# Expert numbers read nine units at a time, and a loop turn of 16 units, in a routed expert stage

### Which function is being tuned?

```python
# x = x + _L1_ffn_ref(_layernorm(x), router_w, w1, b1, w2, b2), 8 experts, top 2
logits = tokens @ router_w.T
probs = softmax(logits)
rw, re = top_k(probs, 2)
rw = rw / max(rw.sum(-1), 1e-12)
combine = zeros((N, E)).at[arange(N)[:, None], re].set(rw)
out = tokens
for e in range(E):
    h = gelu(tokens @ w1[e] + b1[e])
    y = h @ w2[e] + b2[e]
    out = out + combine[:, e:e + 1] * y
```

### What was edited?

Before, TensorE reads the two expert numbers of the next unit in every unit, and once more the two of the first unit of each turn. After, it reads the numbers of nine units (18 numbers) in every eighth unit, behind the transposes of the hidden values, and takes all products of these units from the registers. The loop turn of all engines becomes 16 units; the rings keep 8 buffers, so slots are `u % U`, and the values waited for are recomputed. The part with whole turns in front of the switch to the second table, the turn with the switch and the rest are cut anew. SyncE still reads the two row numbers of each unit one unit at a time.

```diff
-        TURNS_C = UNITS // U
+        LONG = 2 * U
...
         def over_units(eng, unit, second=lambda: None):
             with eng.Fori(0, MIXED) as j:
-                for u in range(U):
+                for u in range(LONG):
                     unit(j, u, 0)
...
-            with eng.Fori(MIXED + 1, TURNS_C - 1) as j:
-                for u in range(U):
+            with eng.Fori(MIXED + 1, LAST) as j:
+                for u in range(LONG):
                     unit(j, u, 1)
-            for u in range(U):
-                unit(TURNS_C - 1, u, 1)
+            for u in range(UNITS - LAST * LONG):
+                unit(LAST, u, 1)
...
+        def slot_rows(t, u):
+
+            return t * (LONG // U * UT * 16) + (u // U + 1) * (UT * 16)
...
-                for i, row in enumerate(loaded(mybir.EngineType.SP, tab_i, t * (U * UT) + u * UT, UT, E1 * CAP + (E1 - 1) * P)):
-                    sp.dma_start(g[u][:, i, :], routed[r][bass.ds(row, P), :]).then_inc(g_loaded[u], 16)
+                for i, row in enumerate(loaded(mybir.EngineType.SP, tab_i, t * (LONG * UT) + u * UT, UT, E1 * CAP + (E1 - 1) * P)):
+                    sp.dma_start(g[u % U][:, i, :], routed[r][bass.ds(row, P), :]).then_inc(g_loaded[u % U], 16)
...
-            def experts_of(t, u):
-                return loaded(mybir.EngineType.PE, tab_i, t * (U * UT) + (TILES + u * UT), UT, E1 - 1)
+            def experts_from(t, u):
+                units = U + 1 if not isinstance(t, int) else min(U + 1, UNITS - t * LONG - u)
+                return loaded(mybir.EngineType.PE, tab_i, t * (LONG * UT) + (TILES + u * UT), units * UT, E1 - 1)
...
             def unit(t, u, r):
-                mine = held_experts[0] if u else experts_of(t, 0)
                 hidden_turned(t, u)
+                at = u % U * UT
+                if at == 0:
+                    held_experts[0] = experts_from(t, u)
                 if comes(t, u, 1):
-                    held_experts[0] = experts_of(*in_turn(t, u, 1))
-                    first_product(t, u, 1, held_experts[0])
+                    first_product(t, u, 1, held_experts[0][at + UT:at + 2 * UT])
                 if comes(t, u, 2):
                     rows_turned(t, u, 2)
-                second_product(t, u, mine)
+                second_product(t, u, held_experts[0][at:at + UT])
```

More of the change, by code:

```diff
@@ L316, in starts @@
             return n[2] + 1 < PAIRS if n[1] == 0 else True
-        MIXED = HALF_UNIT // U
+        MIXED, LAST = HALF_UNIT // LONG, UNITS // LONG
+        SPLIT_AT = HALF_UNIT - MIXED * LONG
         def over_units(eng, unit, second=lambda: None):
             with eng.Fori(0, MIXED) as j:
-                for u in range(U):
+                for u in range(LONG):
                     unit(j, u, 0)
-            for u in range(HALF_UNIT - MIXED * U):
+            for u in range(SPLIT_AT):
                 unit(MIXED, u, 0)
             second()
-            for u in range(HALF_UNIT - MIXED * U, U):
+            for u in range(SPLIT_AT, LONG):
                 unit(MIXED, u, 1)
-            with eng.Fori(MIXED + 1, TURNS_C - 1) as j:
-                for u in range(U):
+            with eng.Fori(MIXED + 1, LAST) as j:
+                for u in range(LONG):
                     unit(j, u, 1)
-            for u in range(U):
-                unit(TURNS_C - 1, u, 1)
+            for u in range(UNITS - LAST * LONG):
+                unit(LAST, u, 1)
         def unit_of(t, u, later=0):
-            return t * U + (u + later)
+            return t * LONG + (u + later)
         def in_turn(t, u, later):
-            return t + (u + later) // U, (u + later) % U
+            return t + (u + later) // LONG, (u + later) % LONG
         def comes(t, u, later):
-            return u + later < U or not isinstance(t, int) or t < TURNS_C - 1
+            return not isinstance(t, int) or t * LONG + u + later < UNITS
+        def slot_rows(t, u):
+            return t * (LONG // U * UT * 16) + (u // U + 1) * (UT * 16)
         @block.sync
@@ L432, in load_unit @@
             def load_unit(t, u, r):
-                sp.wait_ge(slot_used, t * U + (u + 1))
+                sp.wait_ge(slot_used, t * LONG + (u + 1))
                 hold(sp)
-                for i, row in enumerate(loaded(mybir.EngineType.SP, tab_i, t * (U * UT) + u * UT, UT, E1 * CAP + (E1 - 1) * P)):
-                    sp.dma_start(g[u][:, i, :], routed[r][bass.ds(row, P), :]).then_inc(g_loaded[u], 16)
+                for i, row in enumerate(loaded(mybir.EngineType.SP, tab_i, t * (LONG * UT) + u * UT, UT, E1 * CAP + (E1 - 1) * P)):
+                    sp.dma_start(g[u % U][:, i, :], routed[r][bass.ds(row, P), :]).then_inc(g_loaded[u % U], 16)
             sp.wait_ge(table_ready, 1)
@@ L440, in _ @@
             for u in range(U):
-                sp.wait_ge(returned[u], (TURNS_C + 1) * UT * 16)
+                sp.wait_ge(returned[u], (UNITS // U + 1) * UT * 16)
         @block.scalar
@@ L634, in weighted @@
                 act.wait_ge(sel_ready, n + 1)
-                act.wait_ge(returned[u], t * (UT * 16) + UT * 16)
+                act.wait_ge(returned[u % U], slot_rows(t, u))
                 for i in range(UT):
-                    ins = nc.scalar.activation(ysb[u][:, i, :], ps[6 + v][:, i * D:(i + 1) * D], ACT.Copy, scale=wsel[u][:, i, 0:1])
+                    ins = nc.scalar.activation(ysb[u % U][:, i, :], ps[6 + v][:, i * D:(i + 1) * D], ACT.Copy, scale=wsel[u % U][:, i, 0:1])
                 ins.then_inc(y_ready, 1)
@@ L1039, in select @@
                 n = unit_of(t, u)
-                dve.wait_ge(returned[u], t * (UT * 16) + UT * 16)
-                V.tensor_copy(isel[u][:, :, 0:1], g[u][:, :, D + 2:D + 3])
-                V.tensor_copy(wsel[u][:, :, 0:1], g[u][:, :, D + r:D + r + 1]).then_inc(sel_ready, 1)
+                q = u % U
+                dve.wait_ge(returned[q], slot_rows(t, u))
+                V.tensor_copy(isel[q][:, :, 0:1], g[q][:, :, D + 2:D + 3])
+                V.tensor_copy(wsel[q][:, :, 0:1], g[q][:, :, D + r:D + r + 1]).then_inc(sel_ready, 1)
                 dve.wait_ge(sel_ready, n + 1)
@@ L1126, in send_back @@
                 for i in range(UT):
-                    G.indirect_dma_start(out=out, out_offset=bass.IndirectOffsetOnAxis(ap=isel[u][:, i, 0:1], axis=0),
-                                         in_=ysb[u][:, i, :], in_offset=None, bounds_check=TOK - 1, oob_is_err=False,
-                                         compute_op=ALU.add).then_inc(returned[u], 16)
+                    G.indirect_dma_start(out=out, out_offset=bass.IndirectOffsetOnAxis(ap=isel[u % U][:, i, 0:1], axis=0),
+                                         in_=ysb[u % U][:, i, :], in_offset=None, bounds_check=TOK - 1, oob_is_err=False,
+                                         compute_op=ALU.add).then_inc(returned[u % U], 16)
             def all_returned():
                 for u in range(U):
-                    turns = MIXED + (1 if u < HALF_UNIT - MIXED * U else 0)
+                    turns = HALF_UNIT // U + (1 if u < HALF_UNIT % U else 0)
                     pool.wait_ge(returned[u], (turns + 1) * UT * 16)
@@ L1375, in rows_turned @@
                 tt, uu = in_turn(t, u, later)
-                pe.wait_ge(g_loaded[uu], tt * (UT * 16) + UT * 16)
-                turned(uu % V2, lambda i, k: g[uu][:, i, k * P:(k + 1) * P], rows_full)
+                pe.wait_ge(g_loaded[uu % U], slot_rows(tt, uu))
+                turned(uu % V2, lambda i, k: g[uu % U][:, i, k * P:(k + 1) * P], rows_full)
             def first_product(t, u, later, experts):
@@ L1410, in _ @@
             rows_turned(0, 0, 1)
-            first_product(0, 0, 0, experts_of(0, 0))
+            first_product(0, 0, 0, loaded(mybir.EngineType.PE, tab_i, TILES, UT, E1 - 1))
             over_units(pe, unit)
```

### Where does the old version spend its time?

How to read it: one execution, slowest core, us unless ns; L and a number is a source line. 1 busy time by engine, 2 the same in 40 slices (tenths; PEclk the granted TensorE clock), 3 DMA queues, 4 the chain that set the end, 5 groups by cost and what they waited for, 6 DMA issues and landing times. The chain is left out here.

```text
span 2319.0 us, 48590 instructions
## 1 busy us (share of the span) xinstructions
PE 2098.7 (91%) x14913; PEld 1913.6 (83%) x14914; DVE 1385.5 (60%) x4431; ACT 1260.0 (54%) x2742; POOL 1125.9 (49%) x959
## 2 busy tenths in 40 slices
PE   3999999999999999999999999995599999999997
PEld 2888888888888888888888888884589898989897
DVE  5577767777677776777767777665533333333332
ACT  3466655666556565556555566544245455545454
POOL 2134354444444435444345443535366666666666
PEclk9899999999999999999999999997799999999999
DMA  4001122111211112211112111113566666566664
GB/s 142 23 28 47 47 72 68 47 47 48 75 64 47 48 47 72 68 47 47 48 56 83 47 47 47 53 40 128 135 109 106 111 105 110 100 109 109 106 106 60
DMA packets 155373, 167.84 MB, mean 72 GB/s; under 512 B 19290, under 2 KB 146848, under 8 KB 155170
## 3 DMA queue, kind: packets, MB, share of 16 engines
q0 software_dynamic: 51776, 67.69, 16.3%
q1 hardware_dynamic: 101828, 96.57, 14.8%
q10 hardware_dynamic: 1568, 1.09, 0.2%
HBM read 76.57 MB, written 90.80 MB: 72 GB/s over the span
## 5 line engine op out<-in xcount | busy, mean ns | idle before, releaser
L1127 POOL DMA_INDIRECT out<-ysb,isel x272 | 421.9, 1551 | 255.9 <-ACT ysb L637 194.5
L1072 POOL TENSOR_TENSOR rs<-vp,minus_half 128x4 f32<-128x4 f32 (+1 forms) x128 | 170.6, 1333 | 760.6 <-DVE vp L686 613.9
L1091 POOL DMA_INDIRECT routed<-pay,idx x256 | 250.1, 977 | 77.1 <-issue 73.5
L1036 DVE TENSOR_TENSOR hTl<-bank,hTh 128x512 fp32r<-128x512 f32 x136 | 94.0, 691 | 241.4 <-ACT hTh L629 241.4
L664 DVE SCALAR_TENSOR_TENSOR hl<-bank,hh 128x512 fp32r<-128x512 f32 x192 | 130.5, 680 | 167.1 <-ACT hh L454 166.8
L1031 DVE TENSOR_TENSOR gTl<-bank,gTh 128x512 fp32r<-128x512 f32 x136 | 94.0, 691 | 209.4 <-ACT gTh L619 209.4
L1367 PE MATMUL bank<-b1r,ones_r 128*128 x544 | 179.9, 331 | 27.6 <-issue 23.6
L637 ACT ACTIVATE ysb<-bank,wsel 128x256 f32<-128x256 f32 x272 | 114.1, 470 | 145.2 <-PE bank L1158 144.1
L454 ACT ACTIVATE hh<-bank 128x512 fp32r<-128x512 f32 x192 | 115.0, 599 | 119.1 <-PE bank L1158 118.6
L677 DVE BATCH_NORM_STATS2 st<-x 128x6 f32<-128x256 f32 x512 | 177.4, 407 | 1.4 <-DMA x<-in_x 1.3
L624 ACT ACTIVATE hf<-bank 128x512 f32<-128x512 f32 x136 | 81.3, 598 | 170.8 <-PE bank L1158 169.9
(11 more groups left out here) (244 smaller groups left out, 7229.5 us busy)
## 6 DMA issues: line engine op xcount, KB each, us to landing
g<-routed SPq DMA_DIRECT2D x272, 130.0 KB, 2.6
out<-xo SPq DMA_DIRECT2D x32, 512.0 KB, 3.4
adj<-in_adj SPq DMA_DIRECT2D x31, 512.0 KB, 6.8
x<-in_x SPq DMA_DIRECT2D x31, 512.0 KB, 5.5
out<-ysb,isel POOLq DMA_INDIRECT x272, 3.9
routed<-cst SPq DMA_DIRECT2D x32, 130.0 KB, 2.4
routed<-pay,idx POOLq DMA_INDIRECT x256
mstage<-in_w SPq DMA_DIRECT2D x16, 256.0 KB, 5.6
```

What stands on the lines that cost most here:

```text
L1072: G.tensor_tensor(rs[q][:, 0:cols], vp[q][:, 0:cols], minus_half[:, 0:cols], ALU.pow).then_inc(pow_ready[q], 1)
L1091: G.indirect_dma_start(out=routed[i], out_offset=bass.IndirectOffsetOnAxis(ap=idx[s][:, i, t:t + 1], axis=0), in_=pay[s][:, t, :], in_offs ...
L1127: G.indirect_dma_start(out=out, out_offset=bass.IndirectOffsetOnAxis(ap=isel[u][:, i, 0:1], axis=0), in_=ysb[u][:, i, :], in_offset=None, ...
```

### What were the times without the change?

| what | value |
|---|---|
| median of 3 runs | 2319.73 us (2318.85 to 2325.25) |
| profiled execution | 2321.02 us, span 2319.0 us, mean granted TensorE clock 0.947 |
| busy share of the span | PE 91%, PEld 83%, DVE 60%, ACT 54%, POOL 49% |
| PE busy in 1900 to 2000 us (expert stage) | 95.48 us |
| PE busy in 2000 to 2100 us (expert stage) | 92.93 us |
| DMA share in these two stretches | 0.64 and 0.65 |

### What happened to the run time?

Slower: a run takes 2.8% more time than it did.

| kernel | median us | lowest to highest | ratio to before | 95% interval |
|---|---|---|---|---|
| before | 2319.29 | 2318.21 to 2325.25 | | |
| changed | 2383.05 | 2377.25 to 2391.59 | 1.0283 | 1.0249 to 1.0316 |

The changed kernel is slower by 2.8%, 64 us. Its profiled execution took 2377.25 us with a span of 2375.4 us and a mean granted clock of 0.929.

A forecast was written before the change was run, and what follows sets the result against it. TensorE was taken to bound the expert stage: 7.0 to 7.4 us of holds replacing 4.1 per eight units, less what small holds give back, taken as +2.7 us for each of 17 groups, +46 us: 2365 us, range 2325 to 2410.

The forecast's parts named there:

- Slower by about 2%: Whole kernel: 2365 us forecast, +46 us over 17 groups of eight units; chance of slower 0.79.
- the lead of about 1 us that was assumed: TensorE's sequencer in the expert stage: runs ahead by about 1 us, hiding that much of a reading.
- The price of a number: Reading expert numbers on TensorE: about 0.44 us each, from SyncE's 3.69 us for eight, so 18 cost some 8 us.
- The strongest case for the other side: TensorE's large reading is pipelined: 18 numbers about 3 us, holds some 2.5 us per eight units, kernel about 2293 us; faster 0.15.
- What stood there before: Expert stage before: eight units average 37.8 us against 33.7 without holds, so some 4.1 us are holds.
- The reading inside a turn, called nearly hidden: TensorE's reading of two expert numbers inside a turn: nearly hidden, as the sequencer runs ahead by about 1 us.
- The branch: TensorE's loop turn: half of the branches go; a remaining one costs about 0.4 us per eight units when spread.
- the slack that was claimed: Ring depth, stores and the other engines' order stay, with slack enough at this pace; no size given.

### Why was the prediction right, and where its sum was off?

The main cause of the measured outcome: the helper that reads expert numbers into registers adds a run-time check of each number, 0.29 us in TensorE's sequencer, and reading nine units at once lines up 18 of them, 5.2 us, in one place where TensorE has nothing else to run. With these checks taken out of the changed kernel, and its batch and its loop turn kept, the time fell from 2383 to 2258 us.

- **Slower by about 2%, from TensorE's own sequencer.** The prediction was 2365 us in a range of 2325 to 2410, because one large reading in front of a product is exposed, while small ones are mostly hidden behind the sequencer's lead. The kernel took 2383 us. The trace after has no more small holds, and 17 holds of 6.2 us on average in front of a first product, 104.9 us in all. The reading began 1.1 us before the transposes in front of it were done, close to the lead of about 1 us that was assumed.
- **The price of a number.** 0.44 us a number was taken, from a reading of eight on SyncE and of two on TensorE, so 18 would cost 8 us and leave 7.0 to 7.4 us of hold. Measured were 6.2 us. The price was put on the reading as a whole, and this was the term's flaw: the load takes only 0.07 us more for each further number (0.66 us for two, 1.79 us for 18), and the check 0.29 us. The strongest case for the other side, that a large reading is pipelined and 18 numbers take about 3 us, was right about the load and overlooked the checks behind it. The gap of 3.69 us for eight numbers on SyncE, from which the price was taken, held both parts: a load of 1.09 us and eight checks.
- **The clock was no term of the sum.** Behind each of the 17 holds TensorE works at the lower of its two clock levels for some microseconds. The units with a hold lost 38.8 us beside the holds, 2.3 us for each eight units, and most of it is this clock: behind holds where the clock stayed up, in a kernel that reads ten numbers in every fourth unit, only 0.3 us was left beside the hold.
- **What stood there before.** Some 4.1 us of holds per eight units were read from two turns of the kernel before; over the whole stage its excess over 4.21 us a unit, the time of a unit without a hold, was 84.7 us, 5.0 us per eight units. Behind both turns that were read the clock stayed up; it fell behind 5 of the 16 loop turns after the first, at 1.6 us each. The reading inside a turn, called nearly hidden, still put off the first product by 0.25 us a unit, 30 us over the stage; the 4.1 us held this, being taken from the length of whole turns, but put it down to the turn. The branch was given 0.4 us per eight units on top; in the changed kernel it shows only as readings at a loop turn held up by about 6.5 us where those inside a turn are held up by 6.0. With the measured terms, 6.2 + 2.3 - 5.0 = 3.5 us per group of eight units and 17 groups make about 60 us, where the prediction had 2.7 us and 46, and the measured difference is 64. That the sum came within 18 us is in part luck, as its errors have opposite signs: with the measured hold and the measured start, but without the clock, it would have given 6.2 - 5.0 = 1.2 us per eight units, some 20 us in all.
- **The loop turn is no part of the loss.** With the reading put back to two numbers per unit and the turn of 16 kept, the kernel took 2306 us, a ratio of 0.9954 (0.9916 to 0.9993): at most a small gain.
- **The other engines had the slack that was claimed.** With the checks taken out of the changed kernel the units without a reading follow each other in 4.21 us, and TensorE's only wait for another engine from 1655 us on is 1.8 us for VectorE in the last unit, in the kernel before as in the changed one.

What stays open: which holds let the clock fall. In a kernel that reads ten numbers in every fourth unit it fell behind 23 of 34 holds of 3.3 us on average and not behind the other 11, and some 43 us, by estimate, were lost to it. In the kernel before it fell behind 5 of 16 loop turns whose two holds come to 1.9 to 2.2 us, and stayed up behind others of the same length.

### What carries over to other kernels?

Look at which instructions stand behind a register load before putting many values into one: here the load is cheap in bulk and the check of each value is not, so gathering readings that were mostly hidden one by one turned hidden work into a hold, and dropping a check that the way the table is made already ensures was worth 58 us in the kernel before. A batch of sequencer work should be no longer than the lead that the sequencer has (about 1 us here). Compare the starts of neighbouring instructions with those of an undisturbed unit, since small delays need not show as idle time: here they came to most of what the checks cost the kernel before. A hold of TensorE may cost more than its own length, since the work behind it can run at the lower clock.

### What was not expected of the hardware?

- The clock fell behind 5 of 16 loop turns with two holds of about 2 us together, behind 23 of 34 holds of about 3.3 us and behind all of about 6.2 us; in the changed kernel the granted clock was still 1.00 from 1986 to 1990 us, and 0.51 from there until about 1997.
- Taking the checks away gained 58 us in the kernel before, where the small holds were thought to be mostly hidden, and made the batch worth nothing (2258 against 2260 us).
